# Decoder layer on eight cores: products of one accumulator merged, buffers laid out for long DMA runs, work moved between engines

**Profile.** How to read it: one execution, slowest core, us unless ns; L and a number is a source line. 1 busy time by engine, 2 the same in 40 slices (tenths; PEclk the granted TensorE clock), 3 DMA queues, 4 the chain that set the end, 5 groups by cost and what they waited for, 6 DMA issues and landing times.

```text
span 472.4 us, 9485 instructions; the slowest of 8 cores (466.2 to 472.4 us)
## 1 busy us (share of the span) xinstructions
PE 420.8 (89%) x3312; PEld 298.4 (63%) x3312; DVE 326.1 (69%) x498; ACT 243.2 (51%) x325; POOL 102.4 (22%) x110
## 2 busy tenths in 40 slices
PE   0698899799998659488999999999999999999997
PEld 0555667576663344337876867858768588587683
DVE  1687888689988878882867673874847838758141
ACT  1578756677733319344674563553626625536020
POOL 5346556567640033107100000000000000000000
PEclk9999799989999968759999999999999999999999
DMA  4967893864499414004684775493774746832001
GB/s 111 285 206 140 157 194 106 175 199 101 111 237 302 147 44 134 19 27 135 224 268 138 263 210 193 151 293 107 254 265 135 234 169 195 262 104 110 1 2 44
DMA packets 59775, 76.23 MB, mean 161 GB/s; under 512 B 6544, under 2 KB 43920, under 8 KB 59344
## 3 DMA queue, kind: packets, MB, share of 16 engines
q1 hardware_dynamic: 58576, 75.51, 54.4%
q10 hardware_dynamic: 1152, 0.12, 0.2%
HBM read 70.50 MB, written 0.92 MB: 151 GB/s over the span
## 4 chain that ended last, share of the span: by engine, by line
PE 58%; DMA 11%; DVE 11%; SPq 6%; issue 6%; ACT 5%; POOL 1%; DVEq 0%; ACTq 0%; POOLq 0%
PE ps L1336 18%; PE ps L1338 18%; PE ps L1337 18%; SPq L479 4%; DMA room<-decays 4%; DMA spread_c<-in_upT 2%; DMA room<-in_winT 2%; DMA spread_c<-cums 1%; DMA cums<-worka 1%; SPq L424 1%; DMA spread_c<-in_x 1%; DVE win L877 1%; PE ps L1581 1%; DVE wsc L1166 1%; DVE cacc L903 1%
## 5 line engine op out<-in xcount | busy, mean ns | idle before, releaser
L1336 PE MATMUL ps<-bT,win 128*128 128x256 bf16 x256 | 69.8, 273 | 1.0 <-DVE cT L1264 1.0
L1338 PE MATMUL ps<-bT,workb 128*128 128x256 bf16 x256 | 69.8, 273 | 0.0
L1338 PE MATMUL ps<-bT,win 128*128 128x256 bf16 x256 | 69.8, 273 | 0.0
L1337 PE MATMUL ps<-cT,win 128*128 128x256 bf16 x256 | 69.8, 273 | 0.0
L1336 PE MATMUL ps<-bT,worka 128*128 128x256 bf16 x256 | 69.8, 273 | 0.0
L1337 PE MATMUL ps<-cT,worka 128*128 128x256 bf16 x256 | 69.8, 273 | 0.0
L1316 DVE TENSOR_TENSOR gs<-cacc,ps 128x512 f32<-128x512 f32 x32 | 21.9, 684 | 55.0 <-ACT cacc L837 54.8
L829 ACT ACTIVATE xn<-gs 128x512 bf16<-128x512 f32 x32 | 20.1, 629 | 60.2 <-DVE gs L1316 58.0
L837 ACT ACTIVATE cacc<-ps 128x512 f32<-128x512 f32 x32 | 18.8, 587 | 62.2 <-PE ps L1338 62.2
L1319 DVE TENSOR_TENSOR spread_c<-gs,xn 128x512 bf16<-128x512 f32 x32 | 23.3, 728 | 27.7 <-ACT xn L829 27.7
L1299 DVE TENSOR_TENSOR workb<-room,worka 128x1024 bf16<-128x1024 f32 x32 | 37.4, 1222 | 2.5 <-ACT worka L651 2.5
(11 more groups left out here) (276 smaller groups left out, 963.7 us busy)
## 6 DMA issues: line engine op xcount, KB each, us to landing
room<-in_downT SPq DMA_DIRECT2D x32, 512.0 KB, 5.0
room<-in_gateT SPq DMA_DIRECT2D x31, 512.0 KB, 5.1
room<-in_upT SPq DMA_DIRECT2D x31, 512.0 KB, 5.2
room<-in_winT SPq DMA_DIRECT2D x4, 1024.0 KB, 16.2
spread_c<-cums SPq DMA_DIRECT2D x16, 256.0 KB, 6.6
et<-spread SPq DMA_DIRECT2D x8, 448.0 KB
room<-decays SPq DMA_DIRECT2D x48, 64.0 KB, 4.7
wst<-in_woutT SPq DMA_DIRECT2D x8, 256.0 KB, 8.3
```

What stands on the lines that cost most here:

```text
L1336: nc.tensor.matmul(dst, wh, mh, start=first, stop=False)
L1337: nc.tensor.matmul(dst, wh, ml, start=False, stop=False)
L1338: return nc.tensor.matmul(dst, wl, mh, start=False, stop=last)
```

**Timings so far.**

| what | before |
|---|---|
| median of three runs | 475.3 us |
| profiled execution, its own time | 473.99 us |
| span of its slowest core | 472.4 us (cores: 466.2 to 472.4) |
| busy: PE, DVE, ACT, POOL | 420.8, 326.1, 243.2, 102.4 us |
| DMA packets, bytes | 59775, 76.23 MB |
| packets under 512 B, under 2 KB | 6544, 43920 |

**Computes.**

```python
def attn(x):
    z, xBC, dt = split(x @ in_proj.T)            # 1024, 1280, 64 columns
    xBC = silu(conv_b + causal_conv4(xBC, conv_w))
    x, B, C = split(xBC)                         # 64 heads x 16, 128, 128
    dt = softplus(dt + dt_bias); A = -exp(A_log)
    # y[t] = sum over s <= t of (C[t].B[s]) * exp(sum of dt*A over s+1..t) * dt[s] * x[s]
    y = ssd(x * dt, dt * A, B, C) + D * x
    h = y * silu(z)
    return (h * rsqrt(mean(h*h) + eps) * norm_w) @ out_proj.T

x = x + attn(layernorm(x))
x = x + int8_linear_gated(layernorm(x), guw, dnw)      # two quantized linears
x = x + top_p_mixture(layernorm(x), gate_w, up_w, down_w)   # 8 experts, 512 -> 1024 -> 512
```

**Modification.**

- The 64-wide and 32-wide terms, eight matmuls of 64 columns, become four of 128 columns with a combined left operand `xl` and right operand `gl`. Rows 0 to 95 of `xl` come from GpSimd in one multiply (two before); rows 96 to 127 from a new VectorE multiply (`far_block`).
- The states are accumulated in PSUM: VectorE writes six scaled blocks (`x128`, by three multiplies) in place of four, the three matmuls run over 384, 256 and 128 columns, and one ScalarE copy (`kept`) takes the result out. The chain of two GpSimd decays and three VectorE steps (`decay`, `state`) goes away.
- Layouts in DRAM and on chip are changed so that one DMA run is longer: winT, the expert weights, cums, the spread decays and the placed masks. Eight small loads become one, four loads of x become two, and the projection's weights no longer wait for x.
- ScalarE's queue issues the reads of cums two to four, the reload of x and the output weights from the third on; ScalarE's work within a turn is reordered, VectorE's too.

The diff, cut to its core:

```diff
+FAR = P - BL
...
-        cB = [spread_c[:, g].rearrange("p (t h) -> p t h", h=QTR) for g in range(2)]
+        cB = [spread_c[:, g].rearrange("p (t x h) -> p x t h", x=TT, h=QTR) for g in range(2)]
...
+        strips = [v.rearrange("p (j n) -> p j n", j=NB) for v in units]
+        placed_m = [v.rearrange("p (j x h t) -> p x j h t", x=2, j=NB, h=QH) for v in units]
...
-        x128, x64, x32 = (xs[:, b * L:(b + 1) * L].rearrange("p (t c) -> p t c", t=TT) for b in range(3))
+        x128 = xs[:, 0:7 * P].rearrange("p (s c) -> p s c", c=P)
+        xl = xs[:, 7 * P:7 * P + L].rearrange("p (t c) -> p t c", t=TT)
+        two_on = xs[:, 7 * P + L:7 * P + L + HEADS].rearrange("p (q h) -> p q h", h=QH)
...
+        one_on = workb[:, 3968:4096].rearrange("p (q t h) -> p q t h", q=NX, t=2)
         gm32 = workb[:, 2304:2432].rearrange("p (x t) -> p x t", x=TT)
-        goff = workb[:, 2432:2688].rearrange("p (x c t) -> p x c t", x=TT, c=2)
-        g64 = workb[0:CHUNK, 2688:2944].rearrange("p (x t) -> p x t", x=TT)
+        gl = workb[:, 2432:2944].rearrange("p (x t) -> p x t", x=TT)
...
+        def win_in(eng, g):
+            n = KD * GROUPS[g][1]
+            o = P * KD * sum(w for _, w in GROUPS[:g])
+            eng.dma_start(room[:, (4 - g) * UNIT:(4 - g) * UNIT + n],
+                          winT[:, o:o + P * n].rearrange("a (p n) -> (a p) n", p=P)).then_inc(ld_win[g], 16)
...
+        def cums_in(eng, g):
+            eng.wait_ge(cs_w[g], 16)
+            for j in range(NB):
+                r = slice(j * BL, (j + 1) * BL)
+                src = cums[g:g + 1, r, :].rearrange("g s n -> g (s n)").to_broadcast([BL, TT * BL * QTR])
+                eng.dma_start(spread_c[r, g % 2], src).then_inc(cs_r[g], 16)
...
-                return (gateT if n % 2 == 0 else upT)[e, :, c * CW:(c + 1) * CW].rearrange("(k p) n -> p k n", p=P)
-            r = (n - 2 * NCH) * CW
-            return downT[e, r:r + CW, :].rearrange("(k p) n -> p k n", p=P)
+                return (gateT if n % 2 == 0 else upT)[e, c * P:(c + 1) * P]
+            r = (n - 2 * NCH) * P
+            return downT[e, r:r + P]
...
-            for tt in range(TT):
-                sp.dma_start(xc[:, tt], x[:, tt]).then_inc(ld_x[tt], 16)
-            sp.wait_ge(ld_x[1], 16)
-            for g, (c0, n) in enumerate(GROUPS):
-                sp.dma_start(raw_win[g], winT[:, c0:c0 + n].rearrange("(k p) n -> p k n", p=P)).then_inc(ld_win[g], 16)
...
+            for half in range(2):
+                t = slice(2 * half, 2 * half + 2)
+                sp.dma_start(xc[:, t], x[:, t]).then_inc(ld_x[half], 16)
+            for g in range(len(GROUPS)):
+                win_in(sp, g)
...
-                sp.dma_start(cums[g].rearrange("t p h -> p t h"), c32[:, g]).then_inc(cs_w[g], 16)
...
+                sp.dma_start(cums[g], c32[:, g].rearrange("p t h -> p (t h)")).then_inc(cs_w[g], 16)
             def decays_in(q):
-                src = spread[q * QH:(q + 1) * QH, P:].unsqueeze(1).to_broadcast([QH, HD, EW])
-                sp.dma_start(et[:, q % 3], src).then_inc(etd[q % 3], 16)
+                src = spread[q * QH:(q + 1) * QH].rearrange("h u n -> (h u) n")
+                sp.dma_start(et[:, q % 3], src.unsqueeze(1).to_broadcast([2 * QH, HD // 2, EW])).then_inc(etd[q % 3], 16)
...
-            cums_in(0)
+            cums_in(sp, 0)
...
-            cums_in(1)
...
-                if i == 0:
-                    sp.wait_ge(subd, 2)
-                    cums_in(2)
-                if i == 3:
-                    sp.wait_ge(subd, 6)
-                    sp.dma_start(xc, x).then_inc(ld_res, 16)
-                if 1 <= n < NX - 1:
-                    wout_in(n + 1)
...
                     for j in range(NB):
                         r = slice(j * BL, (j + 1) * BL)
-                        sp.dma_start(placed_m[u % 3][r, :, j].rearrange("p x h t -> p x (h t)"), v[r]
-                                     ).then_inc(placed[u % 3], 16)
+                        sp.dma_start(strips[u % 3][r, j], v[r]).then_inc(placed[u % 3], 16)
-                if i == 1:
-                    sp.wait_ge(subd, 4)
-                    cums_in(3)
...
-            def decay(q, k):
-                pool.wait_ge(sadd, 3 * q + k)
-                nc.gpsimd.tensor_tensor(by_head(sa[q % 2][:, k]), by_head(sa[q % 2][:, k - 1]),
-                                        cdec[:, q, k].unsqueeze(2).to_broadcast([P, QH, HD]),
-                                        ALU.mult).then_inc(sdec, 1)
...
+            pool.wait_ge(e128d, 1)
+            nc.gpsimd.tensor_tensor(one_on, e128[:, :, 0:2], cdec[:, :, 1:3], ALU.mult).then_inc(e128d, 1)
+            pool.wait_ge(e128d, 2)
+            nc.gpsimd.tensor_tensor(two_on, one_on[:, :, 0], cdec[:, :, 2], ALU.mult).then_inc(e128d, 1)
+            nc.gpsimd.tensor_tensor(e32[0:BL], e32[0:BL], dt[0:BL], ALU.mult).then_inc(e32d, 1)
             cleared(2)
             difference(0)
             for i in TURN:
                 n, c, y = i + 1, i + 2, i - 1
+                if 0 <= i < NX:
+                    low_of_wout(i)
+                if 2 <= i:
+                    pool.wait_ge(sqd, i - 1)
+                    pool.wait_ge(sqa, i - 1)
+                    nc.gpsimd.tensor_tensor(ssum, ssum, sqb, ALU.add).then_inc(sqa, 1)
                 if 0 <= n < NX:
                     pool.wait_ge(xpd, n + 1)
                     if n:
                         pool.wait_ge(lnd, n)
-                    to_end(x64, e64, n, x64d)
-                    to_end(x32, e32, n, x32d)
-                    decay(n, 1)
+                    to_end(xl, e64, n, xld)
...
-                if 0 <= n < NX:
-                    decay(n, 2)
-                    low_of_wout(n)
-                if 0 <= y < NX - 1:
-                    pool.wait_ge(sqd, y + 1)
-                    pool.wait_ge(sqa, y + 1)
-                    nc.gpsimd.tensor_tensor(ssum, ssum, sqb, ALU.add).then_inc(sqa, 1)
...
+            act.dma_start(small[:], params).then_inc(ld_small, 16)
...
+            def kept(q):
+                act.wait_ge(und, q + 1)
+                if q >= 2:
+                    act.wait_ge(fsd, q - 1)
+                nc.scalar.activation(sa[q % 2], ps[:, 4, 0:(TT - 1) * P].rearrange("p (c n) -> p c n", n=P),
+                                     ACT.Copy).then_inc(sac, 1)
...
             clip = clipped(0)
             for i in TURN:
                 n, c, y = i + 1, i + 2, i - 1
+                if 2 <= i < 7:
+                    squared(i - 2)
+                if 0 <= i < NX:
+                    gate_silu(i)
+                if 2 <= i < 7:
+                    hidden(i - 2)
+                if i >= 0 and c < NX:
+                    conv_in(c + 2)
                 if 0 <= n < NX:
                     own.wait(clip)
                     nc.scalar.activation(eb[n % 3], eb[n % 3], ACT.Exp, scale=-1.0).then_inc(ed, 1)
-                if i == 6:
-                    gate_silu(n)
                 if i == -1:
+                    cums_in(act, 1)
                     win_split(4)
-                elif c < NX:
-                    conv_in(c + 2)
-                if 0 <= n < NX:
-                    act.wait_ge(ld_wout[n % 2], 16 * (n // 2 + 1))
-                    nc.scalar.activation(wout_h[:, n, :], wst[:, n % 2], ACT.Copy).then_inc(wout_high, 1)
                 if i >= 0 and c < NX:
                     conv_out(c + 2)
-                if i == -1:
-                    gate_silu(n)
+                if 0 <= n < NX:
+                    kept(n)
                 if n + 1 < NX:
                     clip = clipped(n + 1)
-                if 0 <= y:
-                    act.wait_ge(yd, y + 1)
-                    nc.scalar.activation(hth[:, y, :], hg[y % 2], ACT.Identity, scale=nw[:, y:y + 1]).then_inc(hid, 1)
-                    act.wait_ge(sqa, y + 1)
-                    nc.scalar.activation(sqb, hg[y % 2], ACT.Square).then_inc(sqd, 1)
-                if 0 < n < NX - 1:
-                    gate_silu(n)
+                if i in (0, 1):
+                    act.wait_ge(subd, 2 * i + 2)
+                    cums_in(act, i + 2)
+                if i == 3:
+                    act.wait_ge(subd, 6)
+                    act.dma_start(xc, x).then_inc(ld_res, 16)
+                if 0 <= n < NX:
+                    split_out(n)
+                if 1 <= n < NX - 1:
+                    wout_in(act, n + 1)
+                if i >= 6:
+                    hidden(y)
+                    squared(y)
...
-                for c in range(2):
-                    o = c * CHUNK + BL
-                    nc.vector.tensor_scalar(goff[:, :, c, :], g[:, :, o:o + BL], first[:, c:c + 1], None, ALU.mult)
-                nc.vector.tensor_copy(g64, g[0:CHUNK, :, CHUNK:]).then_inc(gmr, 1)
+                nc.vector.tensor_copy(gl[0:CHUNK, :, 0:CHUNK], g[0:CHUNK, :, CHUNK:])
+                nc.vector.tensor_copy(gl[CHUNK:FAR, :, FAR:], g[CHUNK:FAR, :, FAR:])
```

(127 more changed lines are left out.)

99 lines of the change are left out of this document (40 added, 59 removed).

**Predicted.** It took latency to bound the kernel up to 60 us, and TensorE mostly in the turns and from 185 us. Savings of 3 + 4 + 2.5 + 2 + 2 = 13.5 us brought 475.3 to 462, 8 times in 10 between 453 and 471.

**After the run.** The edit saved 1.5% of the run time.

The changed kernel takes 467.86 us (median of 4 runs, 467.27 to 468.38) against 475.15 us for the kernel before on the same chip: ratio 0.9851, 95% interval 0.9822 to 0.9879. That is 7.3 us less, where 13 were forecast; the time lies in the stated range of 453 to 471. The profiled execution's slowest core spans 466.1 us. In some executions of these kernels several cores show a lower granted clock and the time is longer: ratios and means over executions leave these out, medians include them, and in the last experiment all six executions are of this kind.

What follows compares the result with a forecast made beforehand.

Steps and rivals of the forecast that it cites:

- What bounds each stage: Up to 60 us latency; in the turns TensorE nearly full, save 80 to 100 us; from 185 us TensorE, 273.55 of 287.
- The front, 3 us for winT: At the start, winT no longer waits for x and has longer runs: 3 us less of 8.51.
- Cums, 4 us: Up to 60 us, longer runs in the write and read of cums: 4 us less of 6.03 and 6.25.
- The third read off SyncE's queue, 2.5 us: From 80 to 100 us, moving the third read of cums off SyncE's queue gives back about 2.5 us.
- The first expert weights, 2 us: Longer runs take 2 us off a 9.96 us wait for these weights, with DMA engines 0.99 busy.
- TensorE in the turns, 0.2 us a turn: Eight matmuls become four, wider states give most back: 0.2 us less a turn, about 2 us in all.
- VectorE's three short steps: In the turns VectorE loses these but gains multiplies: about 0.4 us more a turn, below TensorE's load.
- The fear of VectorE: VectorE bounds all eight turns and ScalarE's queue stalls: 1.5 us more a turn, 478 us; slower by over 0.5%: 0.06.
- the five terms: Savings: winT 3 us, cums 4, third read 2.5, first expert weights 2, TensorE in the turns 2.
- The four on transfers: Savings on loads: winT 3 us, cums 4, third read of cums 2.5, first expert weights 2.

Runs made afterwards that it cites:

- the last experiment: The changed kernel with the states made as before, by VectorE steps and GpSimd decays; median 498.88 us, which can't be compared.

**Why the prediction was right in its direction and too large.**

**Main cause.** Stretches of time below are means of eight cores in the profiled executions: from the multiply that makes the step sizes (dt) to the first block (its multiply by the gate), then seven turns to the eighth block. A clean turn is one that waits for nothing. Two things make the kernel 7.3 us faster (475.15 to 467.86). First, the data layouts with longer DMA runs: put alone into the kernel of before they brought it to 469.4 us, 5.5 us less by the medians, most of it in the turns (71.5 to 69.1 us on the mean core, 74.1 to 69.3 on the slowest), where transfers no longer hold TensorE up. Second, the states accumulated in PSUM: with the states alone made as before, the changed kernel reached the experts 6.3 us later. The two do not add up to 12: the work on the engines and the moves between queues, taken together on top of the layouts, are worth 1.5 us by the medians and 2.2 us on the mean core. The 6.3 us are the price of the old chain of states within the new order of work, where it costs more than it did before.

**What bounds each stage.** Right for the experts: they take 249.6 us before and after. Right for clean turns of the changed kernel: TensorE sets them, since issuing the four merged products as eight again made each clean turn 0.84 us longer (10.47 to 11.31). Incomplete for the rest. In the changed kernel VectorE nearly fills the end of the stretch ahead of the first block: it is busy for 22.6 of the last 24.0 us. And with the old chain of states put back the clean turn took 11.5 to 11.7 us although TensorE had less to do, so the state passed to and fro between VectorE and GpSimd bounds the turn there.

**The front, 3 us for winT.** The prediction let the first projection weights start with x and booked 3 us. Wrong. The step sizes (dt) are reached 0.3 us sooner (22.5 to 22.1 us, mean of eight cores). The wait for winT is gone and x is late: on the slowest core it lands at 8.89 us, where it landed at 6.80, and the norm needs x. That the weights beside it slow it down is likely, but x is also read in two loads in place of four, and neither was tried alone.

**Cums, 4 us.** The prediction took 4 us off the write and the read of the cumulative sums ahead of the first block. The mechanism and the place were wrong. In the kernel before, GpSimd waited 1.6 to 3.9 us for the first read, and with the layouts alone its first subtraction starts 3.1 us sooner after the step sizes (12.5 against 15.5, mean of eight cores). But VectorE's first two mask multiplies, which need its result, end at the same time in both, 24.2 us after the step sizes (24.2 to 24.5 before): the sooner they start, the longer they last, up to 3.2 us where two alone take 1.29, because GpSimd's second subtraction runs then. In the changed kernel that subtraction ends before the masks start, and they end at 22.8. With the layout undone there, the first block came at the same time (44.0 us after the step sizes). What it cost was 4.9 us by the medians and 2.2 on the mean core, in the first turn, where TensorE waited for copies of masks that landed late. And alone in the kernel of before it changed nothing (ratio 0.9986, 0.9954 to 1.0018). That 4.9 is near 4 is an accident.

**The third read off SyncE's queue, 2.5 us.** Wrong. With all these transfers put back on SyncE the changed kernel took 468.0 us, the same as with them on ScalarE, and its mean core was 2.4 us faster. The first two turns took 24.3 us together before and 23.8 after, no more than TensorE's shorter work explains. The slowest core's chain ran through copies of masks of 5.06 to 6.76 us before and of 6.34 and 6.08 us after.

**The masks and the spread decays, no term.** The prediction had no term for their layouts, though the copies of masks stood on the chain. In the first two turns of before TensorE waited for a copy of masks on five cores and behind the spread decays on four; with all the layouts alone it does so on none. The layout of cums alone didn't bring this. Which of the others is needed was not tried.

**The first expert weights, 2 us.** The prediction took 2 us off a wait of 9.96 us for them. Wrong in sum. TensorE was busy all through that wait, and the DMA engines for 0.85 of it; the 0.99 that the prediction names is the share from 140 to 155 us. The window of the kernel before, slowest core (PE, PEld, DVE, ACT, POOL busy, clock, DMA share, GB/s):

```profile
127.00:137.30 10.30, 10.30 (x119) 7.67 (x118) 9.72 (x18) 4.70 (x6) 5.09 (x5) 1.00 0.85 189
```

The transfer on the chain is 6.33 us now, but from the last block to the first normalized tile the kernel now takes 15.1 us where it took 14.4, and 0.7 us more from there to the experts. The layouts alone had 14.2 and 62.6, so this loss comes with the rest of the change. Its cause was not tested and stays open; in the first 5 us behind the last block TensorE is busy for 2.51 us on the mean of the cores, where it was 3.28.

**TensorE in the turns, 0.2 us a turn.** The prediction set the halved low products (the 64-wide and 32-wide terms) against the wider states. Right in kind. In the timelines the low products went from 2.05 to 0.99 us a turn, the states from 0.67 to 1.30, so a turn lost 0.4 us of TensorE's work, twice what was booked. The states' extra 384 columns cost 0.62 us, 1.6 ns a column, or 3.9 cycles of the 2.4 GHz clock. This fits the Trainium skill, FP8 and Floating Point Precision, TensorE Precision Notes, by which true fp32 takes 4 passes through the array; the trace agrees.

**The missing step: the chain of states.** The prediction counted VectorE's three short steps as a saving of busy time, and said GpSimd isn't the bound. What they were is a chain: matmul, VectorE, GpSimd, VectorE, GpSimd, VectorE, then the next matmuls, on engines that are busy with something else when their turn comes. In the waits of before (slowest core, 60 to 140 us) GpSimd's decay waited for VectorE's step for 16.3 us in 80, which says little by itself:

```profile
POOL workb L553 <- DVE workb L969: 16.3, 7, 3.7
```

But with that chain put back alone, the stretch from the step sizes to the first block went from 44.0 to 48.1 us, and the clean turn from 10.47 to between 11.5 and 11.7. The whole change shortened that stretch by 4.5 us (48.5 to 44.0), a gain that stood in no term of the sum. Not all of it is the chain: the first masks end 1.4 to 1.8 us sooner (above), and they still do with the chain put back; and part is the clock (below). In the order of before VectorE's steps wait 1.3 us for the decays in this stretch, with the chain put back into the new order 3.1.

**The clock.** Part of those 4.5 us is the clock. Windows from 44 to 60 us of the slowest core, first of before, then of the changed kernel (the number ahead of the DMA share is the granted clock):

```profile
44.00:48.00 4.00, 3.48 (x23) 2.74 (x24) 2.08 (x3) 3.99 (x4) 2.92 (x3) 0.87 1.05 180
48.00:52.00 4.00, 4.00 (x18) 2.12 (x17) 2.84 (x7) 3.89 (x5) 3.50 (x4) 0.70 0.92 155
52.00:56.00 4.00, 2.75 (x23) 2.42 (x21) 3.85 (x4) 2.59 (x4) 0.49 (x2) 1.00 0.61 151
56.00:60.00 4.00, 3.16 (x64) 2.92 (x64) 3.94 (x2) 2.86 (x3) 2.35 (x1) 0.65 0.95 184
```

```profile
44.00:48.00 4.00, 3.83 (x24) 2.55 (x25) 3.47 (x8) 3.98 (x5) 0.61 (x1) 1.00 0.89 184
48.00:52.00 4.00, 3.86 (x47) 3.35 (x49) 3.94 (x4) 3.96 (x5) 3.47 (x3) 1.00 0.36 85
52.00:56.00 4.00, 3.16 (x56) 1.78 (x48) 3.79 (x4) 2.04 (x4) 1.94 (x1) 1.00 0.48 144
56.00:60.00 4.00, 4.00 (x22) 2.14 (x21) 4.00 (x9) 2.41 (x5) 1.94 (x2) 1.00 1.02 238
```

In the kernel before, the clock drops to its lower level (1.2 of 2.4 GHz) between 44 and 64 us on all eight cores; on the slowest one the twelve matmuls of a projection across the first drop took 4.28 us in place of 2.59. In the changed kernel it holds on all eight up to 64 us. With the layouts alone it fell on seven of eight, and the one core on which it held took 46.3 us from the step sizes to the first block, the others 47.9 to 49.5. With the cums layout alone one core kept it up to 68 us, and it too took 46.3. With the low products split the clock fell once on two cores, which took 45.9 us, and on none of the other six by then, which took 44.3. So an estimate from these cores is that about 2 of the 4.5 us are the clock, and the rest is work and order. On the slowest core of the kernel with the layouts alone TensorE was busy for only 2.32 and 2.03 of the 4 us in the windows from 48 and from 52 us; the fall began at 54.9. What keeps the clock up in the changed kernel was not tried: with the chain of states put back it fell on three cores of eight.

**The fear of VectorE.** The prediction's way to the other side was that VectorE becomes the bound of all turns. VectorE did get more work: three multiplies of scaled blocks a turn, 1.07 us from start to end, in place of one of 0.68, and the far block's 0.68. It did not become the bound of a clean turn, since TensorE's extra 0.84 us there came through in full. Ahead of the first block, where it is busy for 22.6 of 24.0 us, no added VectorE work was tried.

**The range.** That the time fell between 453 and 471 us is in part luck. Of the five terms only TensorE's came true where it was looked for. The four on transfers, 11.5 us together, gave 0.3 us in the front and next to nothing at their other places. Two gains that no term held stood in for them: 4.5 us between the step sizes and the first block, and the turns freed by the longer runs of all layouts together.

**What to carry to other kernels.**

A short step counts by what it makes others wait for, not by its own length: look in the waits for two engines that release each other by turns, and price the whole chain. A transfer on the chain ends up somewhere: before booking it, ask what stands behind it in the same stretch, and whether the engines are then full; here three transfers left the chain and gave next to nothing where they stood, one of them because VectorE was then held up by GpSimd instead, while longer runs in all of them together freed the turns. Read the mean of the cores beside the slowest one: a move between queues that left the metric as it was cost the mean core 2.4 us. And undo one part of a change and also do it alone: the layout of cums was worth 4.9 us in one surrounding and nothing in the other.

**What the runs showed of the hardware.**

- An fp32 product costs TensorE the same with 64 columns as with 128: 271 to 288 ns a record for 64 and 275 for 128, and in the timelines a group of eight records took 1.0 us for either width; so half the products is half the time. When each of the four products was issued as two of 64 columns, a little less came back: sixteen records took 0.84 us more than eight.
- VectorE's multiply made no headway while GpSimd's subtraction ran. The two mask multiplies of 512 columns took 1.29 us in the changed kernel, and 3.20 to 3.22 us on all eight cores in the kernel with the layouts alone, where they began 0.3 us behind a GpSimd subtraction of 2.35 us. The timelines, slowest core, of VectorE and of GpSimd (start, length, engine):

```profile
44.46 3.20 DVE L944 TENSOR_TENSOR decays<-decays,workb 128x512 f32<-128x512 f32 x2 [0.81 <-ACT decays L729]
```

```profile
44.16 2.35 POOL L574 TENSOR_TENSOR decays<-spread_c,worka 128x1024 f32<-128x1024 f32 x1
```

  The subtraction ends at 46.51 us, and 1.15 us later the two multiplies are done, about what they take alone. The Trainium skill, SBUF — State Buffer, section SBUF: two separate sides, says that an operation of either engine that takes the shared port pair holds it for the whole instruction while the other blocks; this trace agrees.
- A multiply on 32 partitions takes as long as on 128: 684 against 680 ns for 512 columns.
